# Fewer warm-up products between two transposes, and tile 2's statistics ahead of tile 1's low part

## The chip, the cores and the metric

The program runs on all 8 cores of one Trainium2 chip, each core on its own part of the batch; the cores exchange nothing. The metric is the device time in microseconds of the slowest core.

## What is computed

Each core takes one x of 512 rows by 512 columns, normalises its rows, and adds an attention block and a gated feed-forward block, both fed by the normalised rows (biases there are none):

```python
xn = _layernorm(x)                                    # mean and variance over the 512 columns
q, k, v = xn @ Wq.T, xn @ Wk.T, xn @ Wv.T             # 16 heads of 128
q, k = _apply_rope(q), _apply_rope(k)
attn = softmax(causal(q @ k.T * scale))
att = (attn @ v) / 3.0 @ Wo.T
hdn = silu(xn @ gate_w.T * gate_s) * (xn @ up_w.T * up_s)      # 1408 wide
out = x + att + hdn @ down_w.T * down_s
```

## The kernel before

All matrix products are made in a 32-bit format of TensorE with operands split in two: a high part (a copy on ScalarE, the first rounding) and a low part (the rest, by a subtraction). A product is then three passes: low by high, high by low and high by high. Weights come as 256 KB units through five staging buffers into `w_ring`; ScalarE writes a unit's high part, VectorE or GpSimd its low part. Unit 0 is the first head's query weight (low part on GpSimd), unit 1 its key weight (low part on VectorE), units 2 to 5 are value weights.

The order on every engine is written out by hand, and engines meet in counting semaphores. An engine works its list strictly in order, so an instruction that waits holds up all that stand behind it.

The change lies in the first 14 us, where x is made ready. x is four tiles of 128 rows. Each tile t goes through a chain over four engines:

1. SyncE issues the load of tile t (`load_x`, line 404).
2. VectorE takes `statistics(t)` (`bn_stats`, line 966) and `variance(t)` (`bn_aggr`, line 970, which writes `mv`).
3. GpSimd takes `root(t)`: `veps` from `mv` (line 878), then `rstd` from `veps` by a power (line 880).
4. VectorE takes `normalise(t)` (line 977), which writes one of two buffers in `probs`; `normalise(2)` therefore waits until tile 0 has been transposed.
5. TensorE transposes it in four products, `transpose_x(t)` (line 451), into the bank `p_sc` (tiles 0 to 2) or `p_o` (tile 3).
6. ScalarE copies the high part to `xt`, `split_x(t)` (line 730), and VectorE subtracts for the low part, also `split_x(t)` (line 983).

TensorE's list at that place, with the part (0: tiles 0 and 1; 1: tiles 2 and 3) in brackets. `first_...` are the query and key products of head 0 (line 457), `high_values` the value products (line 497):

```python
            warm_up(0)
            ...
            transpose_x(0)
            warm_up(1)
            transpose_x(1)
            warm_up(2)
            first_high(0)
            first_low_query(0)
            first_low_inputs(0)
            transpose_x(2)
            first_low_key(0)
            transpose_x(3)
            high_values(0, range(2))
```

`warm_up(n)` (line 446) multiplies a zeroed block as often as `WARM_UPS[n]` says; nothing reads the outcome. `first_high(0)` waits for the high parts of tiles 0 and 1, `first_low_inputs(0)` for their low parts, `first_low_key(0)` for unit 1's low part, which VectorE makes in `split_w(first[0])` (line 931).

Of the kernel before, what the change touches and what calls it, by code (L numbers as in the profile page):

```python
# [81 lines left out]

LAST = 4

WARM_UPS = [24, 6, 3]


PIECES = [(t, slice(0, D)) for t in range(TT - 1)] + [(TT - 1, slice(0, D // 2)), (TT - 1, slice(D // 2, D))]
# [147 lines left out]
def build(nc, x_dram, w_dram, ffns_dram, down_dram, const_dram, out):  # L236
    x_tiles = x_dram.rearrange("(t p) d -> t p d", p=P)
    out_tiles = out.rearrange("(t p) d -> t p d", p=P)
    with ExitStack() as ctx:
# [198 lines left out]
        def _(pe):  # L438
# [4 lines left out]
            def warm_up(part):  # L443
                pe.wait_ge(warm_set, 1)
                for _ in range(WARM_UPS[part]):
                    pe.matmul(p_o[:, 0:2 * P], y[:, 0, HI, 0, 0:P], y[:, 0, HI, 0, 0:2 * P], start=True, stop=True)  # L446
# [80 lines left out]
            def scores(s):  # L527
                pe.wait_ge(qk_lo[0], s + 1)
                pe.wait_ge(qk_hi[1], s + 1)
                for bank, tiles in enumerate(SCORE_ORDER):  # L530
                    for i in tiles:
                        _, at, width = SCORE_AT[i]
                        for q_part, k_part in ((LO, HI), (HI, HI), (HI, LO)):
                            if k_part == LO:
                                pe.wait_ge(qk_lo[1], s + 1)
                            mm = pe.matmul(p_sc[bank][:, at:at + width], qk[:, 0, q_part, i * P:(i + 1) * P],  # L536
                                           qk[:, 1, k_part, 0:width], start=q_part == LO, stop=k_part == LO)
                    mm.then_inc(score_done, 1)

            def transpose_probs(s):  # L540
                pe.wait_ge(prob_done, TT * s + TT)
                for bank, tiles in enumerate(SCORE_ORDER):
                    for j in [TT - 1 - i for i in tiles]:
                        _, at, width = PROB_AT[j]
                        for i in range(j, TT):
                            block_at = score_cols(i).start + j * P
                            to = at + (i - j) * P
                            mm = pe.transpose(p_sc[bank][:, to:to + P], probs[:, block_at:block_at + P], ident[:])  # L548
                    mm.then_inc(pt_done, 1)

            def attend(s):
                g, h = divmod(s, HG)
                pe.wait_ge(v_lo, TT * g + TT)
                if s:

                    pe.wait_ge(y_lo, s)
                first, last = TT - 1 - ORDER[0], TT - 1 - ORDER[-1]
                for bank, tiles in enumerate(SCORE_ORDER):
                    pe.wait_ge(pt_hi, 3 * s + bank + 1)
                    for j in [TT - 1 - i for i in tiles]:  # L560
                        _, at, width = PROB_AT[j]
                        cols = slice(BANK_START[bank] + at, BANK_START[bank] + at + width)
                        for v_part, p_part in ((LO, HI), (HI, HI), (HI, LO)):
                            if p_part == LO:
                                pe.wait_ge(pt_lo, 3 * s + bank + 1)
                            mm = pe.matmul(p_y[:, j * P:], v[:, g % 2, v_part, j, h * DH:(h + 1) * DH],  # L566
                                           probs_t[:, p_part, cols], start=j == first and v_part == LO,
                                           stop=j == last and p_part == LO)
                mm.then_inc(y_done, 1)
# [358 lines left out]
        def _(dve):  # L928
            def split_w(u):
                dve.wait_ge(w_hi, u + 1)  # L930
                nc.vector.tensor_tensor(w_part(u, LO), staged(u), w_part(u, HI).bitcast(F32),  # L931
                                        ALU.subtract).then_inc(w_lo["dve"], 1)
# [31 lines left out]
            def statistics(t):  # L964
                dve.wait_ge(x_in[t], 16)
                nc.vector.bn_stats(stats[:, t], acc[:, t]).then_inc(st, 1)

            def variance(t):
                dve.wait_ge(st, t + 1)
                nc.vector.bn_aggr(mv[:, t], stats[:, t]).then_inc(ag, 1)  # L970

            def normalise(t):
                dve.wait_ge(rs, t + 1)
                if t >= 2:

                    dve.wait_ge(tr_done, t - 1)
                nc.vector.tensor_scalar(xn[t % 2], acc[:, t], mv[:, t, 0:1], rstd[:, t:t + 1],
                                        ALU.subtract, ALU.mult).then_inc(xn_done, 1)

            def split_x(t):  # L980
                dve.wait_ge(tr_hi, t + 1)
                s = slice(t * P, (t + 1) * P)
                nc.vector.tensor_tensor(xt[:, LO, :, s], p_x[t][:].rearrange("p (k n) -> p k n", k=KD),
                                        xt[:, HI, :, s].bitcast(F32), ALU.subtract).then_inc(tr_lo, 1)
# [89 lines left out]
            normalise(0)  # L1074
            normalise(1)
            split_x(0)
            split_x(1)
            statistics(2)
            variance(2)
            statistics(3)  # L1080
            variance(3)
            normalise(2)
            split_w(first[0])
            normalise(3)
            split_x(2)
# [144 lines left out]
```

## Time and profile before

| | |
|---|---|
| median of 3 runs | 333.84 us (333.51 to 334.02) |
| the profiled execution | 333.92 us |
| its span on the slowest core (core 6) | 332.0 us |
| spans of all cores | 330.4 to 332.0 us |
| busy: TensorE, VectorE, ScalarE, GpSimd | 98%, 65%, 63%, 52% of the span |
| granted TensorE clock | 0.996 to 1.000 of full speed |

The span is the time from the first to the last instruction on one core; the execution has 1.92 us outside it. TensorE is busy nearly all the time, so what matters is where it waits. Most of the rows further down are of core 6.

### The profile page before, as it was taken

What the parts mean: (1) busy time and instruction counts of PE and PEld (TensorE: products, weight loads), DVE (VectorE), ACT (ScalarE), POOL (GpSimd) and SP (SyncE); (2) the same over time, 40 slices, a digit from 0 to 9 for tenths busy, and PEclk for the clock granted to TensorE, in tenths of its full rate; (3) what the DMA queues carried; (4) which work ended last, traced back from release to release, by engine and by line L of the source; (5) the groups of instructions that cost most, each with busy time, mean ns of one, the idle gap of its engine ahead of it and who ended that gap; (6) DMA issues with size and microseconds to landing.
All of it is one profiled execution on the core that took longest, in us unless ns stands there. A gap on an engine that the chain in (4) does not pass through costs nothing.

```text
span 332.0 us, 4903 instructions; the slowest of 8 cores (330.4 to 332.0 us)
## 1 busy us (share of the span) xinstructions
PE 324.8 (98%) x1655; PEld 277.0 (83%) x1655; DVE 216.6 (65%) x455; ACT 210.4 (63%) x457; POOL 173.4 (52%) x185
## 2 busy tenths in 40 slices
PE   8999999999999999999999999999999999999993
PEld 8788888888888888888888888888888878878882
DVE  3866858568666565758474646779899965652343
ACT  3567768679766564869464648698888757642320
POOL 3536655476865344496554545688977533310003
PEclk9999999999999999999999999999999999999999
DMA  7833321012730202135302021547556365100003
GB/s 184 237 87 95 99 64 46 19 63 76 179 104 22 67 0 65 32 95 158 97 0 65 6 59 22 126 120 181 131 128 173 85 189 186 32 2 0 0 2 130
DMA packets 15595, 28.42 MB, mean 86 GB/s; under 512 B 1872, under 2 KB 1872, under 8 KB 15568
## 3 DMA queue, kind: packets, MB, share of 16 engines
q1 hardware_dynamic: 15568, 28.07, 31.5%
q8 instruction: 16, 0.26, 0.3%
q14 instruction: 11, 0.09, 0.1%
HBM read 27.01 MB, written 1.05 MB: 85 GB/s over the span
## 4 chain that ended last, share of the span: by engine, by line
PE 84%; issue 11%; POOL 2%; DVE 1%; ACT 1%; POOLq 0%; ACTq 0%; DVEq 0%
PE p_v L232 14%; PE p_q L232 13%; PE p_k L232 13%; PE p_o L232 13%; PE p_sc L536 9%; PE p_y L566 9%; PE p_sc L548 5%; PE p_o L446 2%; PE p_y L232 1%; PE p_sc L232 1%; PE p_y L497 1%; PE p_v L497 1%; POOL w_ring L872 1%; POOL acc L924 1%; PE p_k L457 1%
## 5 line engine op out<-in xcount | busy, mean ns | idle before, releaser
L872 POOL TENSOR_TENSOR w_ring<-w_stage,w_ring 128x512 fp32r<-128x512 f32 x60 | 76.8, 1300 | 49.9 <-ACT w_ring L726 48.5
L892 POOL TENSOR_TENSOR swap<-swap,sin 64x512 f32<-64x512 f32 x32 | 41.6, 1301 | 29.7 <-ACT swap L736 29.7
L726 ACT ACTIVATE w_ring<-w_stage 128x512 fp32r<-128x512 f32 x84 | 48.5, 628 | 9.6 <-DMA w_stage<-in_w 9.4
L887 POOL TENSOR_SCALAR probs<-probs,inv_sum 128x512 f32<-128x512 f32 (+1 forms) x64 | 36.7, 592 | 29.0 <-DVE inv_sum L1002 29.0
L746 ACT ACTIVATE probs<-probs,neg_max 128x512 f32<-128x512 f32 (+1 forms) x64 | 35.2, 553 | 25.6 <-DVE neg_max L995 25.6
L232 PE MATMUL p_q<-xt,w_ring 128*128 128x512 f32 x204 | 49.5, 391 | 0.0
L232 PE MATMUL p_k<-xt,w_ring 128*128 128x512 f32 x204 | 49.2, 389 | 0.0
L995 DVE CUSTOM_DVE_ANT_0 probs<-p_sc,mask 128x512 f32<-128x512 f32 (+1 forms) x64 | 28.9, 489 | 29.9 <-PE p_sc L536 28.4
L232 PEld LDWEIGHTS p_k<-xt,w_ring 128*128 128x128 f32 x204 | 38.3, 188 | 7.9
L232 PEld LDWEIGHTS p_q<-xt,w_ring 128*128 128x128 f32 x204 | 37.3, 188 | 7.2
L232 PE MATMUL p_o<-w_ring,y 128*128 128x512 f32 x156 | 38.0, 392 | 0.0
L232 PE MATMUL p_v<-w_ring,xt 128*128 128x512 f32 x144 | 35.9, 398 | 0.0
L566 PEld LDWEIGHTS p_y<-probs_t,v 128*128 128x128 f32 x192 | 30.5, 189 | 3.6 <-DVE probs_t L1016 0.3
L536 PE MATMUL p_sc<-qk 128*128 128x512 f32 (+2 forms) x192 | 33.2, 322 | 0.0
L566 PE MATMUL p_y<-probs_t,v 128*128 128x512 f32 (+2 forms) x192 | 33.2, 322 | 0.0
L232 PEld LDWEIGHTS p_o<-w_ring,y 128*128 128x128 f32 x156 | 28.5, 188 | 5.5
L536 PEld LDWEIGHTS p_sc<-qk 128*128 128x128 f32 x192 | 30.1, 189 | 2.9 <-DVE qk L1016 0.3
L232 PEld LDWEIGHTS p_v<-w_ring,xt 128*128 128x128 f32 x144 | 26.2, 188 | 5.0
L1016 DVE TENSOR_TENSOR probs_t<-p_sc,probs_t 128x512 fp32r<-128x512 f32 (+1 forms) x48 | 27.0, 588 | 0.0
L754 ACT ACTIVATE probs_t<-p_sc 128x512 fp32r<-128x512 f32 (+1 forms) x48 | 23.5, 535 | 0.6 <-PE p_sc L548 0.2
L1006 DVE TENSOR_TENSOR p_q<-p_q,cos 64x512 f32<-64x512 f32 x16 | 11.1, 691 | 19.5 <-ACT swap L736 19.5
L931 DVE TENSOR_TENSOR w_ring<-w_stage,w_ring 128x512 fp32r<-128x512 f32 x24 | 23.4, 977 | 0.3 <-ACT w_ring L726 0.3
(141 smaller groups left out, 494.1 us busy)
## 6 DMA issues: line engine op xcount, KB each, us to landing
w_stage<-in_w SPq DMA_DIRECT2D x96, 256.0 KB, 3.1
acc<-in_x SPq DMA_DIRECT2D x4, 256.0 KB, 4.6
out<-acc SPq DMA_DIRECT2D x4, 256.0 KB, 2.8
mask<-in_w SPq DMA_DIRECT2D x1, 256.0 KB, 7.8
down_s<-in_down_s SPq DMA_DIRECT2D x1, 256.0 KB, 3.9
cos<-in_const SPq DMA_DIRECT2D x1, 128.0 KB, 7.4
sin<-in_const SPq DMA_DIRECT2D x1, 128.0 KB, 7.8
gu_s<-in_ffns SPq DMA_DIRECT2D x1, 11.0 KB, 3.9
```

The costliest lines, as they stand in the source:

```text
L232: mm = pe.matmul(out, w(a), x(b), start=start and i == 0, stop=stop and i == len(passes) - 1)
L536: mm = pe.matmul(p_sc[bank][:, at:at + width], qk[:, 0, q_part, i * P:(i + 1) * P], qk[:, 1, k_part, 0:width], start=q_part == LO, stop=k_ ...
L566: mm = pe.matmul(p_y[:, j * P:], v[:, g % 2, v_part, j, h * DH:(h + 1) * DH], probs_t[:, p_part, cols], start=j == first and v_part == LO, ...
L726: nc.scalar.activation(w_part(u, HI), staged(u), ACT.Copy).then_inc(w_hi, 1)
L746: nc.scalar.activation(probs[:, cols], probs[:, cols], ACT.Exp, bias=neg_max[:, r:r + 1], scale=-1.0, accum_out=row_sum[:, r:r + 1]).then_ ...
L754: nc.scalar.activation(probs_t[:, HI, cols], p_sc[bank][:, 0:width], ACT.Copy).then_inc(pt_hi, 1)
L872: nc.gpsimd.tensor_tensor(w_part(u, LO), staged(u), w_part(u, HI).bitcast(F32), ALU.subtract).then_inc(w_lo["pool"], 1)
L887: nc.gpsimd.tensor_scalar(probs[:, cols], probs[:, cols], inv_sum[:, r:r + 1], 1.0, ALU.mult, ALU.mult).then_inc(prob_done, 1)
L892: nc.gpsimd.tensor_tensor(swap[0:2 * ROT, c], swap[0:2 * ROT, c], sin[:], ALU.mult).then_inc(qk_sin[c], 1)
L931: nc.vector.tensor_tensor(w_part(u, LO), staged(u), w_part(u, HI).bitcast(F32), ALU.subtract).then_inc(w_lo["dve"], 1)
L995: nc.vector.tensor_tensor_reduce(out=probs[:, score_cols(i)], in0=p_sc[bank][:, at:at + width], in1=mask[:, T - width:], scale=-SCALE, sca ...
L1016: nc.vector.tensor_tensor(to, bank, hi.bitcast(F32), ALU.subtract).then_inc(signal, 1)
```

## The change

Two edits. `WARM_UPS` gives two products where `warm_up(1)` gave six. In VectorE's list `split_x(1)` moves behind `statistics(2)` and `variance(2)`, and `normalise(2)` moves ahead of `variance(3)`. No other engine's list changes, and no instruction is added.

```diff
-WARM_UPS = [24, 6, 3]
+WARM_UPS = [24, 2, 3]
...
             split_x(0)
-            split_x(1)
             statistics(2)
             variance(2)
+            split_x(1)
             statistics(3)
+            normalise(2)
             variance(3)
-            normalise(2)
             split_w(first[0])
             normalise(3)
```

TensorE's list between the transposes of tiles 0 and 1 (a row is a line of the kernel, the operation, the tile written and read, its size and how often), as a difference:

```order
 L451 MATMUL p_sc<-ident,probs 128x128 x4
-L446 MATMUL p_o<-y 128x256 x6
+L446 MATMUL p_o<-y 128x256 x2
 L451 MATMUL p_sc<-ident,probs 128x128 x4
```

Four warm-up products are gone, and the transpose of tile 1 stands behind two.

VectorE's list from `normalise(0)` and `normalise(1)` (the first row) to `normalise(3)` (the last), as a difference. L983 is the low part of a tile, L966 the statistics, L970 the variance, L977 `normalise`, L931 the low part of weight unit 1:

```order
 L977 TENSOR_SCALAR probs<-acc,mv,rstd 128x512 x2
-L983 TENSOR_TENSOR xt<-p_sc,xt 128x4x128 x2
+L983 TENSOR_TENSOR xt<-p_sc,xt 128x4x128
 L966 BN_STATS stats<-acc 128x6
 L970 BN_AGGR mv<-stats 128x2
+L983 TENSOR_TENSOR xt<-p_sc,xt 128x4x128
 L966 BN_STATS stats<-acc 128x6
+L977 TENSOR_SCALAR probs<-acc,mv,rstd 128x512
 L970 BN_AGGR mv<-stats 128x2
-L977 TENSOR_SCALAR probs<-acc,mv,rstd 128x512
 L931 TENSOR_TENSOR w_ring<-w_stage,w_ring 128x512
 L977 TENSOR_SCALAR probs<-acc,mv,rstd 128x512
```

Tile 2's statistics and variance now stand between the low parts of tiles 0 and 1. Tile 3's variance, which stood ahead of `normalise(2)`, stands behind it, right ahead of unit 1's low part.

## Rows read from the trace of the kernel before

**Rows 1.** Spans and mean granted clock of the cores: the slowest.
```profile
core 6: 332.0 us, clock 0.999
```

**Rows 2.** Waits from 26 us on: TensorE's longest (total, times, longest us).
```profile
PEld p_q L616 <- ACT swap L769: 0.4, 1, 0.4
```

**Rows 3.** Timeline of TensorE, core 6: start us, duration us; brackets: idle before.
```profile
1.26 5.49 PE L446 MATMUL p_o<-y 128*128 128x256 f32 x24 [1.26 <-DVE y L1068]
...
7.29 0.97 PE L446 MATMUL p_o<-y 128*128 128x256 f32 x6
8.09 0.60 PE L451 MATMUL p_sc<-ident,probs 128*128 128x128 f32 x4
...
9.38 0.73 PE L457 MATMUL p_q<-xt,w_ring 128*128 128x256 f32 x4 [0.33 <-ACT xt L730]
...
12.42 0.66 PE L451 MATMUL p_sc<-ident,probs 128*128 128x128 f32 x4 [0.34 <-DVE probs L977]
...
13.60 0.60 PE L451 MATMUL p_o<-ident,probs 128*128 128x128 f32 x4
13.95 1.29 PE L497 MATMUL p_y<-w_ring,xt 128*128 128x512 f32 x4
15.08 1.07 PE L497 MATMUL p_v<-w_ring,xt 128*128 128x512 f32 x4
```

**Rows 4.** Timeline of VectorE, core 6.
```profile
5.88 0.52 DVE L977 TENSOR_SCALAR probs<-acc,mv,rstd 128x512 f32<-128x512 f32 x1
7.12 0.55 DVE L977 TENSOR_SCALAR probs<-acc,mv,rstd 128x512 f32<-128x512 f32 x1 [0.72 <-POOL rstd L880]
8.21 0.69 DVE L983 TENSOR_TENSOR xt<-p_sc,xt 128x512 fp32r<-128x512 f32 x1 [0.54 <-ACT xt L730]
9.36 0.69 DVE L983 TENSOR_TENSOR xt<-p_sc,xt 128x512 fp32r<-128x512 f32 x1 [0.46 <-ACT xt L730]
9.97 0.68 DVE L966 BATCH_NORM_STATS2 stats<-acc 128x6 f32<-128x512 f32 x1
10.69 0.18 DVE L970 BATCH_NORM_AGGREGATE mv<-stats 128x2 f32<-128x6 f32 x1
...
11.82 0.55 DVE L977 TENSOR_SCALAR probs<-acc,mv,rstd 128x512 f32<-128x512 f32 x1 [0.15 <-POOL rstd L880]
12.28 0.68 DVE L931 TENSOR_TENSOR w_ring<-w_stage,w_ring 128x512 fp32r<-128x512 f32 x1
12.88 0.54 DVE L977 TENSOR_SCALAR probs<-acc,mv,rstd 128x512 f32<-128x512 f32 x1
```

**Rows 5.** Timeline of GpSimd, core 6: the roots of tiles 1 and 3.
```profile
6.06 0.39 POOL L878 TENSOR_SCALAR veps<-mv 128x1 f32<-128x1 f32 x1 [0.52 <-DVE mv L970]
...
11.86 0.19 POOL L878 TENSOR_SCALAR veps<-mv 128x1 f32<-128x1 f32 x1
```

**Rows 6.** Timelines of VectorE and GpSimd near 262 us, core 6: two weight low parts.
```profile
262.26 1.00 DVE L931 TENSOR_TENSOR w_ring<-w_stage,w_ring 128x512 fp32r<-128x512 f32 x1
...
262.67 1.75 POOL L872 TENSOR_TENSOR qk<-w_stage,qk 128x512 fp32r<-128x512 f32 x1
```

**Rows 7.** The page's groups: weight low parts on GpSimd (busy, mean ns of one).
```profile
L872 POOL TENSOR_TENSOR w_ring<-w_stage,w_ring 128x512 fp32r<-128x512 f32 x60 | 76.8, 1300 | 49.9 <-ACT w_ring L726 48.5
```

**Rows 8.** Timeline of VectorE, core 3: low parts of tiles 0 and 1.
```profile
7.74 0.69 DVE L983 TENSOR_TENSOR xt<-p_sc,xt 128x512 fp32r<-128x512 f32 x1 [0.25 <-ACT xt L730]
8.89 0.69 DVE L983 TENSOR_TENSOR xt<-p_sc,xt 128x512 fp32r<-128x512 f32 x1 [0.45 <-ACT xt L730]
```

**Rows 9.** Load of tile 2: SyncE's timeline, then us to landing, cores 6, 3.
```profile
2.66 0.91 SPq L404 DMA_DIRECT2D acc<-in_x  x2
...
acc<-in_x SPq DMA_DIRECT2D x1, 256.0 KB, 5.4
...
acc<-in_x SPq DMA_DIRECT2D x1, 256.0 KB, 6.5
```

**Rows 10.** Timeline of TensorE, core 2: transpose of tile 0.
```profile
6.61 0.63 PE L451 MATMUL p_sc<-ident,probs 128*128 128x128 f32 x4 [0.87 <-DVE probs L977]
```

## The prediction, made before the changed kernel was run

> **What bounds the kernel now.** I read the spans first, then the waits of TensorE, then the timelines of all engines over the first 28 us. The slowest core's span is 332.0 us [rows 1]. From 26 us on TensorE's longest wait is 0.4 us [rows 2], so behind the start there is one unbroken chain of products. Whatever moves TensorE at 14 us moves the end by the same amount, earlier or later.
>
> In the start TensorE waits twice after the warm-up: 0.33 us for the high part of tile 1 (9.38) and 0.34 us for tile 2 (12.42) [rows 3]. A third stall is inside a group. The four value products at 13.95 take 1.29 us, the four like them at 15.08 take 1.07 us. The 0.2 us between them is a wait, in which the second waits for ScalarE's copy of weight unit 3. This copy stands behind ScalarE's copy of tile 2, so it comes earlier if tile 2 is transposed earlier. The thing to follow is therefore when tile 3's transpose starts, 13.60 before, since the long run of products begins behind it.
>
> **The warm-up products.** In core 6 tile 1 is normalised at 7.12 + 0.55 = 7.67 [rows 4]. TensorE could take it up some 0.04 us later, but six warm-up products from 7.29 hold it until 8.09 [rows 3]. Two, at (8.09 - 7.29) / 6 = 0.133 us each, are over at 7.56. The transpose then starts at 7.71, 0.38 us earlier, and the first query product at 9.00 instead of 9.38. This alone would be the gain if VectorE kept its order, because `split_x(1)` at 9.36 waits for the same copy [rows 4].
>
> With the new order it does not reach the end. `split_x(1)` now follows tile 2's statistics on VectorE, which end after the copy of tile 1 is there in either case. The query products run ahead until they meet `first_low_inputs(0)`, and TensorE waits there or before tile 2. So I cost the four missing products at nothing; if VectorE were early, they would be worth up to 0.38 us.
>
> **VectorE's new order, step by step** (core 6, times as offsets from the start S0 = 8.21 of `split_x(0)`). From [rows 4]: a low part is followed by statistics after 9.97 - 9.36 = 0.61; statistics to variance 0.72; variance to the next instruction 0.10.
>
> - tile 2's statistics: S0 + 0.60 = 8.81. Tile 2 landed at 2.66 + 5.4 = 8.06 [rows 9], so nothing is waited for.
> - its variance at S0 + 1.32, `split_x(1)` at S0 + 1.42 = 9.63 (before: 9.36), tile 3's statistics at S0 + 2.02.
> - `normalise(2)` at S0 + 2.62 = 10.83. Its root is ready by then: variance to `normalise` took 11.82 - 10.69 = 1.13 [rows 4], which gives 10.66. Before: 11.82, so tile 2 is 0.99 us earlier. TensorE takes it at 10.83 + 0.58 = 11.41 or, if its own queue is longer, at about 11.56 (9.00 + 2.56).
> - tile 3's variance, now behind `normalise(2)`: 0.46 after its start (12.28 - 11.82), over 0.18 later, at S0 + 3.26 = 11.47. Before, it stood ahead, and GpSimd took its root while VectorE was in `normalise(2)`.
> - `split_w(first[0])` starts 0.10 after the variance does, at 11.39, and takes 0.68 us, to 12.07.
>
> Now the root of tile 3. Without an obstacle variance to `normalise` is 1.13 again, so `normalise(3)` would start at 11.29 + 1.13 = 12.42. But GpSimd's `veps` begins some 0.08 us after the variance, when VectorE has just begun `split_w`. Two rows show the two engines holding each other up. `veps` of tile 1 began at 6.06 inside `normalise(0)` (5.88 to 6.40) and took 0.39 us, until 6.45, where the next took 0.19 [rows 4, 5]. Near 262 us a weight low part on GpSimd began at 262.67 inside one of VectorE (to 263.26) and took 1.75 us, where the mean of such is 1.30 us [rows 6, 7]. So I expect `veps` to last until `split_w` is over, at 12.1, then as after `normalise(0)`: end of the blocker at 6.40 to `normalise(1)` at 7.12, 0.72 us [rows 4]. That gives 12.07 + 0.72 = 12.79, against 12.88 before. Against it speaks `veps` of tile 3 itself, which began 0.04 us behind `normalise(2)` and took only 0.19 us [rows 5]: who comes first gets through. Here VectorE's next instruction stands in its own queue and GpSimd has to be told by a semaphore, so I take the held one; the other bound is 0.37 us less. The Trainium skill says the same in "SBUF — State Buffer", Who interferes with whom: a VectorE instruction with two SBUF inputs contends with a GpSimd instruction that reads SBUF, and whoever issues first has the shared pair for the whole instruction. By that rule `normalise(3)` starts at 12.79, and without it at 12.42.
>
> - the transpose of tile 3 then starts 0.58 us after `normalise(3)` starts: 13.37 instead of 13.60, a gain of 0.23 us. Unit 1's low part at 12.07 is early enough for `first_low_key(0)` between the transposes.
> - the 0.2 us stall at 13.95 goes: tile 2's transpose at 11.56 lets ScalarE end unit 3 near 13.4, ahead of the second value product at 13.9.
>
> Core 6: -0.23 - 0.20 = -0.43 us.
>
> **The other cores.** The same sum in general: tile 3's transpose was at S1 + 4.24 (S1 the start of `split_x(1)`, 9.36 to 13.60) and will be at S0 + 5.16, plus the time by which tile 2 lands after S0 + 0.60. Gain or loss is S0 - S1 + 0.92 + lateness - 0.20. In core 3 [rows 8] S1 - S0 is 1.15 and tile 2 landed at 2.66 + 6.5 = 9.16 [rows 9], 0.82 us after 8.34; that is -1.15 + 0.92 + 0.82 - 0.20 = +0.39 us. Those two cores are near the ends; the other six lie between about -0.45 and +0.1, and the mean of the eight is -0.11 us. Which core is slowest is partly chance, so I take the middle between the slowest core's -0.43 and the mean's -0.11: -0.27 us.
>
> The profiled execution took 333.92 us for a span of 332.0 us, 0.08 above the median of the runs. I set the sum against that median: 333.84 - 0.27 = 333.6 us. A change under 0.2% (0.67 us) can't be told from none here, and this is one.
>
> **The rivals.**
>
> (a) GpSimd isn't held: `veps` gets through ahead of `split_w`. Each core is 0.37 us better, core 6 at -0.80 and the mean at -0.48, so 333.0 to 333.4. Row 11.86 speaks for it, the place of the semaphore against it. Chance 0.18, about half of it beyond 0.2%.
>
> (b) The clock falls. With four products less, TensorE does little between the two transposes; should the granted clock fall there to the lower of its two levels (1.2 GHz), products would cost more until it is back. The first 24 took 5.49 us, 0.23 each, against 0.133 [rows 3]. Some 20 products up to 12 us at 0.1 us more each are 2.0 us, of which the 0.34 us wait at 12.42 takes some: about +1.7 us, 335.5. It decides from about 11 slowed products on. Against it: in core 2 TensorE stood idle for 0.87 us ahead of tile 0's transpose, and this then took 0.63 us, as fast as elsewhere [rows 10]; here the idle time added is under 0.5 us. In "TensorE: Matmul & The Clock Gate", Part 4: PE-mode transpose, the Trainium skill holds that transposes don't count as busy for the clock as products do, and that speaks for this rival. Chance 0.05. This is the one on the slower side.
>
> (c) Tile 2 lands late in the slowest core. `split_x(1)` now stands behind a load that it had nothing to do with, and TensorE's low products behind that. As in core 3, +0.39 us: 334.2. It would be slower by more than can be told from landings after about 9.9 on core 6's clock (8.81 + 0.43 + 0.67); the latest read is 9.16. Chance 0.10, a third of it beyond 0.2%.
>
> (d) Nothing moves: what tile 2 gains, tile 3's later root and the wait in it take back on all cores. 333.8. Chance 0.07.
>
> The forecast itself has 0.60.
>
> **How the numbers follow.** The forecast's own range, from core to core, is -0.45 to +0.39 us, 333.4 to 334.2; (a) reaches down to 333.0; runs of one kernel lie 0.2 to 0.3 us around their median. I give 332.9 to 334.4, which leaves out (b). Faster by over 0.2%: half of (a), 0.09, and 0.07 for a slowest core that gains more than core 6. Slower: (b) 0.05, of (c) 0.03, and 0.06 for an end that falls worse. The rest, 0.70, is no change.
>
> **What the profile will show.** In a core like 6: tile 1's transpose at 7.7; tile 2's `normalise` at 10.8 and its transpose at 11.4 to 11.6; `veps` of tile 3 longer than 0.5 us and `normalise(3)` near 12.8, with VectorE idle for 0.7 us ahead of it (rival (a): 0.19 us, and 12.4); the value products in 1.07 us instead of 1.29. TensorE at 22 us stands 0.1 to 0.45 us earlier, and this shift stays the same to the end. I am wrong if the four missing products slow the ones behind them, if the shift at 22 us is larger than 0.6 us, or if a wait of more than 0.2 us appears behind it.

## The result, and the profile after

The changed kernel is slower by 0.2%: 334.30 us median of 22 runs against 333.79 of 22 runs for the kernel before; ratio of the means 1.0020, 95% interval 1.0012 to 1.0028. The forecast was 333.6 us, 0.2 us less than before; what came is 0.5 us more. Executions in the chip's slower state, in which the cores of one die show a lower granted clock, are left out of every ratio and mean span below.

Spans of the cores after, where [rows 1] stood at 332.0 for core 6:

```profile
core 0: 331.0 us, clock 0.997
core 1: 331.9 us, clock 0.999
...
core 3: 332.2 us, clock 0.995
...
core 6: 331.5 us, clock 0.999
core 7: 332.4 us, clock 0.999
```

The mean of the eight is 331.70, before it was 330.99: 0.71 us more, spread over nearly all cores. Core 6, whose rows carried the forecast, is the only one that got shorter, by 0.5 us. No clock fell: every core's mean granted clock is 0.995 of the upper level (2.4 GHz) or more, before it was 0.996 or more. TensorE's busy line hardly knows the difference:

```profile
PE 323.5 (97%) x1651; PEld 275.2 (83%) x1651; DVE 215.3 (65%) x455; ACT 210.5 (63%) x457; POOL 173.6 (52%) x185
```

**The start.** Timeline of core 6 after, TensorE first (start us, duration us; brackets: idle before), to be laid beside [rows 3]:

```profile
7.80 0.66 PE L451 MATMUL p_sc<-ident,probs 128*128 128x128 f32 x4 [0.32 <-DVE probs L977]
...
9.14 0.73 PE L457 MATMUL p_q<-xt,w_ring 128*128 128x256 f32 x4 [0.33 <-ACT xt L730]
...
11.68 0.60 PE L451 MATMUL p_sc<-ident,probs 128*128 128x128 f32 x4
...
13.05 0.66 PE L451 MATMUL p_o<-ident,probs 128*128 128x128 f32 x4 [0.30 <-DVE probs L977]
...
13.46 1.17 PE L497 MATMUL p_y<-w_ring,xt 128*128 128x512 f32 x4
```

Then VectorE and GpSimd, to be laid beside [rows 4, 5]:

```profile
7.91 0.69 DVE L983 TENSOR_TENSOR xt<-p_sc,xt 128x512 fp32r<-128x512 f32 x1 [0.17 <-ACT xt L730]
8.52 0.70 DVE L966 BATCH_NORM_STATS2 stats<-acc 128x6 f32<-128x512 f32 x1
...
10.53 0.53 DVE L977 TENSOR_SCALAR probs<-acc,mv,rstd 128x512 f32<-128x512 f32 x1
10.97 0.17 DVE L970 BATCH_NORM_AGGREGATE mv<-stats 128x2 f32<-128x6 f32 x1
11.06 0.66 DVE L931 TENSOR_TENSOR w_ring<-w_stage,w_ring 128x512 fp32r<-128x512 f32 x1
...
11.23 0.54 POOL L878 TENSOR_SCALAR veps<-mv 128x1 f32<-128x1 f32 x1 [0.89 <-DVE mv L970]
...
12.45 0.55 DVE L977 TENSOR_SCALAR probs<-acc,mv,rstd 128x512 f32<-128x512 f32 x1 [0.72 <-POOL rstd L880]
```

`normalise(2)` stands at 10.53, `veps` of tile 3 takes 0.54 us beside `split_w` instead of 0.19, and VectorE is idle for 0.72 us ahead of `normalise(3)`. All eight cores show these 0.54 and 0.72 us. `veps` ends at 11.77, just behind `split_w` (11.06 + 0.66 = 11.72). Tile 3's transpose starts 5.14 us after `split_x(0)`, which is at 7.91 here. At TensorE's last group of products the eight cores stand -0.06, +0.32, -0.50, +0.33, +0.32, -0.17, -0.91 and +0.49 us from where they stood before, mean -0.02. So TensorE has not become later, and the 0.71 us lie behind it.

**The end.** Core 1 shows it best. First the kernel before: VectorE's last add, then the last output transfer with its time from issue to landing, and the queues from 326 to 328 us (packets, MB, share of the time of 16 DMA engines in the window):

```profile
327.06 0.42 DVE L1064 TENSOR_TENSOR acc<-p_y,acc 128x256 f32<-128x256 f32 x1
...
out<-acc SPq DMA_DIRECT2D x1, 256.0 KB, 2.5
...
q8 instruction: 1, 0.02, 3.0%
```

Core 1 after: the same two, and the queues from 328 to 334 us.

```profile
327.38 0.42 DVE L1064 TENSOR_TENSOR acc<-p_y,acc 128x256 f32<-128x256 f32 x1
...
out<-acc SPq DMA_DIRECT2D x1, 256.0 KB, 3.6
...
q8 instruction: 1, 0.02, 1.5%
```

The last add is 0.32 us later and the span 1.4 us longer. The transfer behind the add takes 3.6 us instead of 2.5. The queues called instruction carry, by their name, the engines' programs; q8 has 16 packets of 16 KB in the span. In the kernel before, its last one began at 326.8 and took 0.9 us, so it was over when the last output transfer, issued at about 327.6, had only begun. After, it began at 328.5, took 1.5 us, and lay in that transfer. As a mean over the cores the last output transfer took 2.99 us before and 3.72 us after. With -0.02 us for TensorE that makes the 0.71 us. In each core of after, 15 of the 16 DMA engines report the transfer done some 2.0 to 2.2 us behind its issue, and the last one comes 1.2 to 2.1 us behind them. This last report comes 1.46 to 1.53 us behind the end of the q8 packet in all eight cores, though the packets end 1.8 to 2.9 us behind the issue: the landing moves with the packet. The Trainium skill, in "DMA: Bandwidth & Descriptors", Queues, rings and completion order, says that a DMA engine's semaphore increment lands only after every earlier write of that engine, across its queues. By that rule the one engine that holds the instruction packet reports last, and the reports of the eight cores of after agree. Which engine it is the trace doesn't tell.

TensorE's program is 8 instructions shorter, since each product left out was a weight load and a matmul. The theory from here on: the start is worth next to nothing (-0.02 us at TensorE's end, forecast -0.11), and the shorter program moves the last instruction load into the last output transfer. Rivals: the new order costs the time at the start after all, or the quieter start does something that lasts.

**One smaller thing.** Cores 3 and 7 wait at 35 us, where they did not before; TensorE is 0.49 and 0.64 us later behind it than ahead of it. Core 7, ScalarE and TensorE of before, then of after:

```profile
29.15 0.64 ACT L726 ACTIVATE w_ring<-w_stage 128x512 fp32r<-128x512 f32 x1 [1.68 <-DMA w_stage<-in_w]
...
35.18 1.25 PE L548 MATMUL p_sc<-ident,probs 128*128 128x128 f32 x10
```

```profile
29.80 0.63 ACT L726 ACTIVATE w_ring<-w_stage 128x512 fp32r<-128x512 f32 x1 [2.52 <-DMA w_stage<-in_w]
...
35.57 1.31 PE L548 MATMUL p_sc<-ident,probs 128*128 128x128 f32 x10 [0.43 <-POOL probs L887]
```

The first exponentials stand on ScalarE behind a copy whose weights landed 0.65 us later. In a second execution of the same kernel (e6 below) neither core waits there. In the kernel before core 5 has such a wait (0.39 us at 35.2) and cores 2 and 6 have one of 0.3 us at 93, and these three are gone after. So such waits come and go from one execution to the next, here with the landing of a load. In the mean of the eight cores these five waits come to less than 0.1 us.

### The profile page after: what moved, and what is told of

Read it like the earlier page. It is cut to its first block, busy times and chain, and to the rows that moved or that the text cites. A ratio compares the mean times of both kernels' runs of the same rounds, so it can differ in the third digit from the quotient of the medians.

```text
span 332.4 us, 4895 instructions; the slowest of 8 cores (331.0 to 332.4 us)
## 1 busy us (share of the span) xinstructions
PE 323.5 (97%) x1651; PEld 275.2 (83%) x1651; DVE 215.3 (65%) x455; ACT 210.5 (63%) x457; POOL 173.6 (52%) x185
## 4 chain that ended last, share of the span: by engine, by line
PE 76%; issue 11%; POOL 4%; DMA 3%; ACT 2%; DVE 1%; SPq 1%; POOLq 0%; DVEq 0%; ACTq 0%
PE p_v L232 14%; PE p_q L232 13%; PE p_k L232 13%; PE p_o L232 12%; PE p_y L566 9%; PE p_sc L536 9%; PE p_sc L548 5%; DMA acc<-in_x 2%; POOL w_ring L872 1%; DMA w_stage<-in_w 1%; POOL probs L887 1%; PE p_sc L232 1%; POOL acc L924 1%; ACT w_ring L726 1%; PE p_q L457 0%
## 5 line engine op out<-in xcount | busy, mean ns | idle before, releaser
L746 ACT ACTIVATE probs<-probs,neg_max 128x512 f32<-128x512 f32 (+1 forms) x64 | 35.2, 553 | 25.6 <-DVE neg_max L995 25.5
L931 DVE TENSOR_TENSOR w_ring<-w_stage,w_ring 128x512 fp32r<-128x512 f32 x24 | 23.4, 980 | 0.3 <-ACT w_ring L726 0.3
```

Source lines behind the costliest of these rows:

```text
L746: nc.scalar.activation(probs[:, cols], probs[:, cols], ACT.Exp, bias=neg_max[:, r:r + 1], scale=-1.0, accum_out=row_sum[:, r:r + 1]).then_ ...
```

## The experiments

Two measures are given besides the ratio. **Gap** is the last output transfer, from its issue to SyncE's next instruction behind it, which comes 0.02 us after the last report of its landing and 0.4 us ahead of the end of the span; mean over the eight cores of the profiled execution. **Mean span** is the mean over the cores and over the timed executions, against the kernel before on the same chip, with a 95% interval; it doesn't depend on which core happens to be slowest. Where an expectation says "output load", the output transfer is meant. Times of different groups come from different chips.

### First group: which half of the change

Kernel before: 334.42 us.

**e1_warmups_only**, the warm-ups alone.

```diff
-WARM_UPS = [24, 6, 3]
+WARM_UPS = [24, 2, 3]
```

> The kernel before with two warm-up products between the transposes instead of six; VectorE's order is that of before. Theory T (the tail): with four products fewer, TensorE's last 16 KB load of instructions (the queue 'q8 instruction') falls into the last output load and holds one of its 16 DMA engines, so the stretch from the last product to the end of the span grows by about 0.7 us on the mean of the cores (6.2 before, 7.0 in the changed kernel). The start gains 0.1 to 0.3 us. Expected: 334.1 to 334.4, ratio 1.001 to 1.002, slower than before although the start is faster. Theory F (the front: VectorE's new order and its waits cost the time): this kernel is faster than before, 333.5 to 333.7, with a tail as before.

334.27 us, ratio 0.9994 [0.9977, 1.0012]; mean span +0.22 +-0.16 us, gap 3.87 us. The time of the slowest core decides nothing, and the expected ratio of 1.001 to 1.002 isn't seen, but the gap is as long as in the changed kernel without any change on VectorE.

**e2_vector_order_only**, the order alone.

```diff
             split_x(0)
-            split_x(1)
             statistics(2)
             variance(2)
+            split_x(1)
             statistics(3)
-            variance(3)
             normalise(2)
+            variance(3)
```

> The changed VectorE order with six warm-up products, so TensorE's program is that of before to the instruction. Theory T: the tail is as before (6.2 us on the mean from the last product's group to the end), and the time is 333.6 to 333.9, ratio 0.9995 to 1.000: the order alone is worth about -0.1 us. Theory F: the slowdown comes with the order, 334.2 to 334.5, ratio 1.0015 or more, whatever the tail does.

334.43 us, ratio 1.0005 [0.9983, 1.0027]; mean span +0.15 +-0.19, gap 3.07. The order alone leaves the gap about where it was. Neither the expected gain of 0.1 us nor the rival's loss can be told from this.

**e3_pad_third_warmup**, the changed kernel, with the four products put back behind tile 1's transpose, where TensorE is otherwise idle (0.33 us ahead of the first query products in the changed kernel, 0.01 us here, means over the cores).

```diff
-WARM_UPS = [24, 2, 3]
+WARM_UPS = [24, 2, 7]
```

> The changed kernel with the four products put back, not between the transposes but in the third warm-up (seven instead of three), behind the transpose of tile 1; TensorE's program is as long as before. Theory T: tail as before, 333.6 to 333.9, that is 0.5 us faster than the changed kernel although it does more work. Theory F, and the theory that only the number of products between the transposes matters: as the changed kernel, 334.2 to 334.5.

334.64 us, ratio 0.9999 [0.9979, 1.0019]; mean span +0.21 +-0.19, gap 3.34. Of the 0.73 us at the end half is back. The 0.5 us that the theory expected are not seen in the time; the ratio is inconclusive, like the two above.

**e4_short_first_warmup**, the kernel before with four products less in the first warm-up, where TensorE waits anyway.

```diff
-WARM_UPS = [24, 6, 3]
+WARM_UPS = [20, 6, 3]
```

> The kernel before with four products fewer in the first warm-up (20 instead of 24), which ends before tile 0 is normalised in any case; everything else as before. Theory T: the program is as short as that of the changed kernel, so the tail grows by 0.7 us and the time is 334.2 to 334.5. Theory F: nothing changes, 333.7 to 333.9.

334.72 us, ratio 1.0012 [0.9993, 1.0031]; mean span +0.45 +-0.17, gap 3.65. The gap is long again, with the old order and six products between the transposes. How much of the 0.45 belongs to the start isn't known: the one profiled execution starts late (`split_x(0)` at 8.29 on average, 8.00 before), so the gap is the cleaner witness. The expected rise of the time is within the noise.

### Second group: the length alone

Kernel before: 334.27 us. The edit is 16 waits of TensorE on a condition that is met already; two go into one instruction, so they add 8.

**e5_after_padded**, the changed kernel at its length before.

```diff
+            for _ in range(16):
+                pe.wait_ge(warm_set, 1)
```

> The changed kernel, with the eight instructions that the four missing products had (a weight load and a product each) replaced by eight instructions that only wait for a semaphore that is long set, behind the first warm-up. TensorE does the work of the changed kernel from a program as long as that of before. Theory T (place of the last instruction load): the mean over the cores' spans falls by 0.4 to 0.6 us against the unpadded changed kernel of the same set, and the wait for the last output load is 3.0 to 3.3 us, not 3.7. Rival (the four products themselves, or the clock): no difference from the unpadded one within 0.1 us.

334.38 us, ratio 1.0003 [0.9991, 1.0014]; mean span +0.07 +-0.14, gap 3.42. The gap was expected at 3.0 to 3.3 us and is longer: three of the eight cores have the third last load before 320 us, as most cores have at this length, and five have it at 322 us or later, as in the changed kernel.

**e6_after_again**, the changed kernel itself, for comparison on this chip.

> The changed kernel again, on the same chip as the others of this set: ratio to before 1.001 to 1.003, mean span 0.4 to 0.7 us above before's, and TensorE's last three 16 KB instruction loads at about 323, 324 and 328.4 us in all cores. If it is not slower than before here, the slowdown hangs on the chip.

334.49 us, ratio 1.0005 [0.9993, 1.0018]; mean span +0.49 +-0.18, gap 3.73. The slowest core's ratio, expected at 1.001 to 1.003, isn't clear of none on this chip; the mean span shows the loss as expected. Between e5 and e6 there are only the 8 instructions: 0.42 +-0.20 us of mean span. As e5 is within 0.07 +-0.14 us of the kernel before, this is all of the loss that can be measured. The start doesn't tell the two apart: tile 3's transpose stands 5.36 us behind `split_x(0)` in e5 and 5.39 in e6. Core 1 of e5 first, its span, the packet in the queues from 326 to 328 us and the last transfer; there is no packet of q8 behind 328 us. Then core 1 of e6, where it is found from 328 to 334 us.

```profile
core 1 of [0, 1, 2, 3, 4, 5, 6, 7], span 330.3 us
...
q8 instruction: 1, 0.02, 3.7%
...
out<-acc SPq DMA_DIRECT2D x1, 256.0 KB, 2.6
```

```profile
core 1 of [0, 1, 2, 3, 4, 5, 6, 7], span 332.0 us
...
q8 instruction: 1, 0.02, 1.4%
```

VectorE's last add starts at 326.79 in the one and at 326.85 in the other:

```profile
326.79 0.42 DVE L1066 TENSOR_TENSOR acc<-p_y,acc 128x256 f32<-128x256 f32 x1
```

```profile
326.85 0.42 DVE L1064 TENSOR_TENSOR acc<-p_y,acc 128x256 f32<-128x256 f32 x1
```

The same work ends within 0.06 us, and the core's span differs by 1.7 us.

**e7_variance_first_padded**, as e5, and `variance(3)` back ahead of `normalise(2)`.

```diff
             statistics(3)
-            normalise(2)
             variance(3)
+            normalise(2)
             split_w(first[0])
```

> As the padded changed kernel, but tile 3's variance again ahead of tile 2's normalisation, so that GpSimd takes the root of tile 3 while VectorE normalises tile 2 and splits the weight. Theory of the held root: GpSimd's add takes 0.19 us instead of 0.54, tile 3's transpose starts 4.5 to 4.7 us after tile 0's low part (5.3 in the changed kernel), and TensorE stands 0.4 to 0.6 us earlier at 15 us than in the padded changed kernel. If that carries to the end, 333.3 to 333.5 against before's 333.8 on an ordinary chip, ratio 0.9985; if a later wait (the weight load ahead of the first exponentials) takes it back, ratio 0.9995 to 1.000.

334.71 us, ratio 1.0013 [0.9997, 1.003]; mean span +0.14 +-0.14, gap 3.32. At the start it is better than e5: tile 3's transpose stands 5.12 us behind `split_x(0)` on average, against 5.36. But the expectation of 4.5 to 4.7 us, with a root that isn't held (0.19 us), failed: `veps` takes 0.41 us in all eight cores, beside `normalise(2)`. The time doesn't show the gain.

**e8_before_padded**, the kernel before with the 16 waits, 8 instructions longer than it was.

> The kernel before with the same eight instructions added: no work, the program eight instructions longer. Theory T: before sits near the edge (three of its eight cores show the instruction loads of the short program), so eight more bring every core to the loads at 319 and 323.5 us, and the wait for the last output load to 2.5 to 3.0 us: mean span 0.1 to 0.4 us shorter than before's. Rival (length of the program doesn't matter): equal to before within 0.05 us.

334.25 us, ratio 1.0000 [0.9987, 1.0014]; mean span -0.04 +-0.19, gap 2.90. Seven of the eight cores have the last loads early, where all were expected, and the shorter mean span (0.1 to 0.4 us) isn't seen.

### Third group: longer programs, and the best mixture

Kernel before: 333.92 us.

**e9_after_padded_16**, as e5 with 32 waits: 8 instructions more than before the change.

```diff
+            for _ in range(32):
+                pe.wait_ge(warm_set, 1)
```

> The changed kernel with 16 extra instructions in TensorE's program (32 waits on a condition already met, behind the first warm-up), so that the program is 8 instructions longer than before the change instead of 8 shorter. Theory (the end of the span is set by where the last instruction load of TensorE's program falls against the last output load): with the length of the padded kernel before, the gap from the last event before the final output to the end comes down from 3.7 to about 2.9 us, mean over the cores, and the mean of the cores' spans comes out at the kernel before within 0.1 us, where the changed kernel itself stood 0.5 us above it. Rival 1 (the added time comes from the new order at the start): the mean span stays 0.4 to 0.5 us above the kernel before and the gap only reshuffles. Rival 2 (padding costs time of its own at the start): tile 3's transpose starts over 0.2 us later against the first low part than in the changed kernel (5.29 us).

333.73 us, ratio 1.0002 [0.9988, 1.0015]; mean span -0.14 +-0.14, gap 3.04. With 16 instructions that do nothing, the changed kernel's loss is gone, and with it rival 1. Rival 2 fell as well: tile 3's transpose stands at 5.16 us.

**e10_variance_first_padded_16**, as e7 with the 32 waits.

> As the one before, and tile 3's variance stands ahead of tile 2's normalisation again, as it did before the change (tile 2's statistics stay ahead of tile 1's low part). Theory: the gap at the end is about 2.9 us as in every program of this length, and the front is that of the padded kernel with this order, where tile 3's transpose started 5.12 us after the first low part against 5.36 with the changed order, so the mean of the cores' spans is 0.1 to 0.2 us under the kernel with the changed order and at most at that of the kernel before. Rival: the length has nothing to do with it, the gap is 3.3 us or more as in the shorter padded one, and the mean span is 0.1 us or more above the kernel before.

333.36 us, ratio 0.9985 [0.9976, 0.9994]; mean span -0.28 +-0.13, gap 2.83. This version beats the kernel before, which ran beside it. Against e9, of the same length, it gains 0.14 +-0.16 us of mean span, which can't be told from none. Core 6 at the start:

```profile
7.97 0.69 DVE L985 TENSOR_TENSOR xt<-p_sc,xt 128x512 fp32r<-128x512 f32 x1 [0.83 <-ACT xt L732]
...
10.79 0.54 DVE L979 TENSOR_SCALAR probs<-acc,mv,rstd 128x512 f32<-128x512 f32 x1
10.96 0.41 POOL L880 TENSOR_SCALAR veps<-mv 128x1 f32<-128x1 f32 x1 [0.56 <-DVE mv L972]
11.24 0.68 DVE L933 TENSOR_TENSOR w_ring<-w_stage,w_ring 128x512 fp32r<-128x512 f32 x1
...
11.46 0.88 POOL L882 TENSOR_TENSOR rstd<-veps,half 128x1 f32<-128x1 f32 x1
...
12.38 0.55 DVE L979 TENSOR_SCALAR probs<-acc,mv,rstd 128x512 f32<-128x512 f32 x1 [0.45 <-POOL rstd L882]
...
12.98 0.66 PE L451 MATMUL p_o<-ident,probs 128*128 128x128 f32 x4 [0.26 <-DVE probs L979]
```

The root is held twice here (0.41 and 0.88 us), by `normalise(2)` and by `split_w`, and is still earlier: in core 6 `normalise(3)` starts 4.41 us after `split_x(0)` instead of 4.54, and tile 3's transpose 5.01 instead of 5.14.

**e11_before_padded_16**, the kernel before with the 32 waits.

> The kernel before with 16 extra instructions in TensorE's program at the same place, nothing else. Theory: the last instruction load comes earlier still and is out of the last output load in nearly all cores; gap 2.6 to 2.9 us against 3.0, mean of the cores' spans 0 to 0.3 us under the kernel before, median time the same within 0.2%. Rival (the gap depends on the length in no simple order, or the fetches have another cause): gap 3.0 us or more.

333.79 us, ratio 1.0000 [0.9986, 1.0014]; mean span -0.07 +-0.14, gap 2.96. The expectation of a still shorter gap (2.6 to 2.9 us) failed: three cores have the last load late again and a gap of 3.6 to 3.9 us.

**e12_warmups_only_padded**, the warm-ups alone at the length before (e1 with the 16 waits).

> Two warm-up products in place of six, the order of VectorE as before, and 8 extra instructions, so that TensorE's program has exactly its length before. Theory: the two warm-ups alone, without the padding, had the longer gap (3.9 us) and no gain; with the length restored the gap is 3.0 to 3.3 us and what the fewer warm-ups give at the start is left over: 0.1 to 0.2 us off the mean of the cores' spans against the kernel before. Rival (the gap of the short kernels comes from the shorter activity at the start and not from the program's length): the gap stays at 3.6 us or more and the mean span 0.2 us above the kernel before.

333.90 us, ratio 1.0000 [0.999, 1.0009]; mean span -0.07 +-0.17, gap 2.93. Against e1's 3.87 us the gap is 0.94 shorter, so the rival (the shorter activity at the start) fell. The gain of 0.1 to 0.2 us at the start can't be told from none.

### All of them by length

| TensorE's program against before | kernels | gap, us | cores with the early pattern |
|---|---|---|---|
| 8 shorter | changed, e1, e4, e6 | 3.72, 3.87, 3.65, 3.73 | 0 of 32 |
| same | before, e2, e3, e5, e7, e12 | 2.99, 3.07, 3.34, 3.42, 3.32, 2.93 | 30 of 48 |
| 8 longer | e8, e9, e10 | 2.90, 3.04, 2.83 | 18 of 24 |
| 16 longer | e11 | 2.96 | 4 of 8 |

The early pattern: the third last packet of q8 begins before 320 us, and the last one near 327; in the other it begins behind 321 us, and the last one mostly between 327.5 and 329 (medians 327.1 and 328.4). The 112 cores of the profiled executions, sorted by the start of the last packet against the issue of the last output transfer: over 0.4 us ahead, 40 cores, mean gap 2.74 us; 0.1 to 0.4 ahead, 17 cores, 3.08; later, 55 cores, 3.72. The four short kernels lie in the last class on average, with their packet 0.6 to 0.9 us behind the issue. That class isn't theirs alone: leave the four out, and the three classes have 40, 17 and 23 cores with mean gaps of 2.74, 3.08 and 3.67 us. The place of the packet, and not the kernel, goes with the gap. In all 112 cores the last report comes 1.4 to 2.3 us behind the packet's end.

## Why the prediction was wrong

**The start came as forecast in core 6 and in the mean.** `normalise(2)` was put at S0 + 2.62, with S0 the start of `split_x(0)`, and stands there (7.91 to 10.53). The held root was put at over 0.5 us with 0.72 us of idle time behind it: 0.54 and 0.72. `normalise(3)` at S0 + 4.58 came at S0 + 4.54, tile 3's transpose at S0 + 5.16 came at S0 + 5.14. Over the eight cores it is 5.29 us, where 5.16 and the mean lateness of tile 2 as measured after, 0.14 us, make 5.30. Core 3 agrees only by luck. It was forecast at +0.39 us for a tile 0.82 us late. TensorE's end there came at +0.33, but tile 2's statistics started at 8.63, 0.77 us behind `split_x(0)` where 0.61 is no delay: 0.16 us late. Its second four value products stand where they stood before (14.62 and 14.61), and what follows is the wait at 35 us. The latest tile was core 1's, with VectorE idle for 0.32 us.

**One term was mis-sized.** The stall inside the value products was to give 0.20 us. From tile 3's transpose to the second four value products it was 1.48 us before and is 1.42 after, in core 6 and as a mean: 0.06 us. In core 6 ScalarE's copy of unit 3 now ends at 13.43, ahead of the first value product (13.46), as forecast, and the group of four still takes 1.17 us and not 1.07: of the 0.2 us half was not the wait, and the transpose ahead of it, which now starts after idle time, takes 0.66 instead of 0.60. With 0.06 for 0.20 the forecast mean of -0.11 becomes +0.03; measured is -0.02. Core 6 gained 0.91 instead of 0.43, of which 0.30 is an earlier `split_x(0)` and 0.24 a wait at 93 us that this execution doesn't have. To take the middle between this core and the mean was thus a choice for too large a gain. That the measured time still lies inside the range of 332.9 to 334.4 us is luck: its upper end was there for late landings of tile 2.

**The step that failed** is "Whatever moves TensorE at 14 us moves the end by the same amount", and with it the sum that took what lies behind TensorE's last product as fixed. The last output transfer grew from 2.99 to 3.72 us, and the change did that with no step on the path: it made TensorE's program 8 instructions shorter. e5 against e6 shows it with nothing else changed (0.42 +-0.20 us), e1 and e4 show the long gap with VectorE's old order, e12 (the same work as e1) has the short one at the length before. The prediction had left 0.06 for "an end that falls worse", without a mechanism. "So I cost the four missing products at nothing" holds for the work of the products, but not for their instructions.

**The rivals.** (a), `veps` not held, fell in all eight cores. (b), the clock, fell: the first query products take 0.73 us as before [rows 3]. (c) shows in core 1 (0.32 us of waiting for tile 2) and hardly in core 3, for which it was worked out; at TensorE's end core 1 stands at +0.32. The wait at 35 us in cores 3 and 7 is the wait of more than 0.2 us that the prediction named as a sign against itself; e6 has none there in either core, and the loss stays. (d) is close to what the start did. None of the four had its place at the end of the kernel.

**What stays open.** Why the third last packet comes in one of two patterns at the same length isn't known; a simple rule of longer programs and earlier packets ends at e8, since e11 is no better. That the last loads on q8 are TensorE's is inferred, from their following its length, and from size: 16 packets of 16 KB are 262 KB, and the compiled programs of the other four engines are 94 KB together, TensorE's is 305 KB. How a packet that began ahead of the issue delays the transfer isn't shown either: in core 0 of before it began 0.7 us ahead, and all 16 reports came together, 2.8 to 3.1 us behind the issue, which one late DMA engine doesn't explain. The new order on VectorE gives between -0.14 and +0.15 us where the program isn't shorter (e9, e5, e2), which is nothing that can be measured. The better place of `variance(3)` is worth 0.13 us on core 6 at the start, but only e10 shows a gain and e7 doesn't, so how much of e10's 0.15% is the order and how much the length isn't settled. Each gap comes from one execution per kernel.

## What to carry to other kernels

Count instructions as well as work: in a kernel whose end is a short output transfer, look in the queues' view for an instruction packet in that last stretch, and compare it in both kernels before a difference under 1 us is put down to the schedule. When a small edit moves TensorE as forecast and the end moves otherwise, read the end's gap for every core first. A few instructions without work are a cheap test, and here they also undid the loss; how many it takes was found by trying, and 16 on the kernel before (e11) brought nothing.

## What was unexpected of the hardware

- Loads of program text run all through the span: 16 packets of 16 KB on q8, 0.9 to 2.5 us each in the kernels before and after, on the same DMA engines as the data. In the last output transfer one goes with about 1 us more (3.72 us, against 2.74 where it began over 0.4 us ahead of the issue).
- Eight instructions in TensorE's compiled program of 4,773 shift the odds that it falls there: 0 of 32 cores had the early pattern in the short kernels, 30 of 48 at the length before.
- GpSimd's one-column operations were held not only by a low part, which reads two tiles (0.19 us became 0.54), but also by `normalise`, which reads one (0.41 us in e10, 0.39 in [rows 5]).
